# A graph layer on one core: gate scores read from PSUM, scatter sums of one set in one bank, and the low comparison on VectorE moved apart from the key comparison

**Profile.** The page is one execution under the profiler, slowest core; times in us unless marked ns, Lnnn a source line. Parts: engine busy times, 40 slices in busy tenths (PEclk is TensorE's granted clock), DMA queues, the critical chain, the costliest instruction groups (busy, mean ns, idle before and its releaser), DMA issues.

```text
span 2251.9 us, 53903 instructions
## 1 busy us (share of the span) xinstructions
PE 2057.1 (91%) x18202; PEld 1994.3 (89%) x18202; DVE 2015.9 (90%) x4413; ACT 1995.7 (89%) x6980; POOL 1659.9 (74%) x1578
## 2 busy tenths in 40 slices
PE   4536999999999999999999999999999999999997
PEld 3524999999999999999999999999999999999997
DVE  5966899999999999999999999999999999999984
ACT  1368999999999999999999999999999999999944
POOL 5575777777777777777777777777777777777770
PEclk8765999999999999999999999999999999999999
DMA  7862222222222222222222222222222222322255
GB/s 170 234 170 60 56 60 61 60 60 61 62 60 64 61 61 62 62 62 60 62 61 61 61 61 61 62 60 62 59 62 62 57 63 61 62 61 61 59 163 182
DMA packets 167472, 171.57 MB, mean 76 GB/s; under 512 B 79461, under 2 KB 131735, under 8 KB 166943
## 3 DMA queue, kind: packets, MB, share of 16 engines
q0 software_dynamic: 49856, 102.96, 20.8%
q1 hardware_dynamic: 114564, 61.63, 11.0%
q10 hardware_dynamic: 2776, 3.52, 0.7%
HBM read 141.32 MB, written 26.65 MB: 75 GB/s over the span
## 4 chain that ended last, share of the span: by engine, by line
ACT 55%; PE 19%; DVE 15%; issue 8%; DMA 2%; POOL 1%; ACTq 0%; DVEq 0%; SPq 0%
ACT big L910 43%; PE ps L1465 10%; ACT gate_ring L906 10%; DVE big L1209 5%; PE ps L1450 3%; PE ps L1460 2%; DVE gate_ring L1193 2%; DMA row_ring<-node_table,set_idx 1%; DVE key_hot L1179 1%; PE ps L1471 1%; PE ps L1472 1%; DVE lo_hot L1172 1%; DVE big L1138 1%; POOL row_ring L782 1%; ACT n_blk L915 1%
## 5 line engine op out<-in xcount | busy, mean ns | idle before, releaser
L782 POOL DMA_INDIRECT row_ring<-node_table,set_idx x1480 | 1571.3, 1062 | 477.1 <-issue 329.2
L910 ACT ACTIVATE big<-set_score,big 128x128 f32<-128x128 f32 x5096 | 1632.0, 393 | 82.6 <-PE ps L1465 82.6
L1465 PE MATMUL ps<-big 128*128 128x128 f32 x10192 | 1443.8, 281 | 0.0
L1465 PEld LDWEIGHTS ps<-big 128*128 128x128 f32 x10192 | 1261.4, 192 | 0.0
L1209 DVE TENSOR_TENSOR big<-ps,big 128x784 f32<-128x784 f32 x832 | 803.4, 966 | 7.8 <-ACT big L910 5.1
L1450 PE MATMUL ps<-gate_ring,row_ring 128*128 128x64 f32 x2960 | 534.9, 263 | 76.4 <-DVE gate_ring L1193 71.8
L1450 PEld LDWEIGHTS ps<-gate_ring,row_ring 128*128 128x128 f32 x2960 | 453.3, 193 | 123.8 <-DVE gate_ring L1193 111.2
L1193 DVE SCALAR_TENSOR_TENSOR gate_ring<-lane,set_rel,gate_ring 128x64 f32<-128x64 f32 x1480 | 415.0, 281 | 137.2 <-ACT gate_ring L906 131.3
L906 ACT ACTIVATE gate_ring<-set_win,row_ring 128x64 f32<-128x64 f32 x1480 | 491.7, 340 | 26.4 <-DMA row_ring<-node_table,set_idx 25.8
L1460 PE MATMUL ps<-key_hot,lo_hot 128*128 128x196 bf16 x3328 | 426.1, 251 | 14.5 <-DVE key_hot L1179 9.8
L1179 DVE TENSOR_TENSOR key_hot<-lane_key,set_key 128x1568 bf16<-128x1568 bf16 x416 | 402.7, 968 | 0.0
(11 more groups left out here) (129 smaller groups left out, 924.9 us busy)
## 6 DMA issues: line engine op xcount, KB each, us to landing
row_ring<-node_table,set_idx POOLq DMA_INDIRECT x1480
big<-in_x_dram SPq DMA_DIRECT2D x48, 256.0 KB, 4.9
h_blk<-hT_spill SPq DMA_DIRECT2D x97, 64.0 KB
node_table<-big SPq DMA_DIRECT2D x24, 258.0 KB
hT_spill<-big SPq DMA_DIRECT2D x24, 256.0 KB, 5.4
out_dram<-big SPq DMA_DIRECT2D x24, 256.0 KB
set_win<-dst_scores SPq DMA_DIRECT2D x148, 32.0 KB
set_score<-dst_scores SPq DMA_DIRECT2D x52, 64.0 KB
```

Of the source, the lines that this page charges most:

```text
L782: nc.gpsimd.indirect_dma_start(row_ring[:, t % ROWS_RING, :], None, table, bass.IndirectOffsetOnAxis(ap=set_idx[:, t // SET % 2, t % SET:t ...
L910: return nc.scalar.activation(a_buf[b % 2][:, h, :], set_score[:, b % 2, :], ACT.Sigmoid, bias=m_all[:, h, D:ROW])
L1465: return nc.tensor.matmul(ps[:, AM_BANK, 0:P], m_all[:, h, 0:D], a_buf[b % 2][:, h, :], start=h == 0, stop=h == HI - 1)
```

**Starting point.**

- time, median of 3 runs: 2254.96 us (2253.78 to 2255.19)
- profiled execution: 2253.67 us, its span 2251.9 us
- share of the span busy: PE, DVE, ACT, POOL: 91%, 90%, 89%, 74%
- chain of work that ended last: ACT 55%, PE 19%, DVE 15%, issue 8%
- largest lines of that chain: `dense_gate` on ACT 43%, `block_part` on PE 10%, `gate` on ACT 10%, `keep_pairs` on DVE 5%
- dense gates (ACT, 128x128): 5,096 of 393 ns
- sparse gates (ACT, 128x64): 1,480 of 340 ns
- gathers (POOL): 1,480 of 1,062 ns
- adding a group (DVE, 128x64): 218 ns each
- lo_hots (DVE): 416 of 685 ns

**Computes.**

```python
h = jnp.maximum(_layernorm(x, axis=-1), 0.0)
xs = h[src]
xd = h[dst]
att = jax.nn.sigmoid(xs @ W_att[:d] + xd @ W_att[d:] + b_att)
messages = (xs @ W_msg + b_msg) * att
aggregated = jax.ops.segment_sum(messages, dst, num_segments=num_nodes)
gi = aggregated @ W_ih.T + b_ih
gh = h @ W_hh.T + b_hh
...
r = jax.nn.sigmoid(i_r + h_r)
z = jax.nn.sigmoid(i_z + h_z)
n = jnp.tanh(i_n + r * h_n)
h_new = (1.0 - z) * n + z * h
...
return x + gamma * (h_new - mean) * jax.lax.rsqrt(var + BN_EPS) + beta
```

**Patch.** ScalarE copies the destination scores of a dense block (`keep_score`, 128x128) and of a group's window (`keep_window`, 128x64) from SBUF into PSUM bank 6, and `dense_gate` and `gate` read them there. The sums of the four groups of a set lie beside each other in one PSUM bank. VectorE adds all four at once (`add_set`), at the second tile of the next set, and TensorE issues the first two scatters of a set together with its third tile, after those additions. `lo_hots` moves from the third step of a beat of five to the first; `key_hots` stays at the fourth. The copies are placed between the gates in ScalarE's order.

```diff
--- before.py
+++ after.py
@@ -36,7 +36,7 @@
 PARTS = 36
 PARTS_AT = 3
 DENSE_AT = 7
-GROUP_LAG = 3
+SET_LAG = 2
 GRU_AT = (2, 10, 18, 26, 33)
 RZ_AT = (8, 16, 23, 32, 39)
 U_AT = (10, 18, 25, 34, 40)
@@ -70,7 +70,17 @@
 def groups_before(u, s):
-    return GROUPS if u == BLOCKS and s > LAST_TILES + GROUP_LAG else max(0, tiles_before(u, s) - GROUP_LAG - 1) // GROUP
+    if u == BLOCKS and s > LAST_TILES + SET_LAG:
+        return GROUPS
+    return GROUPS_S * (max(0, tiles_before(u, s) - SET_LAG) // SET)
+
+
+def scattered_at(t):
+
+    k, i = t // SET, t % SET
+    if k == 0 or i > 3:
+        return (t,)
+    return ((), (), (t - 2, t - 1), (t - 1, t))[i]
 def groups_needed(j):
@@ -314,7 +324,7 @@
         bn_all = sb("bn_all", [P, BLOCKS + STEPS, 6])
         ps = ctx.enter_context(nc.psum_tensor("ps", [P, 8, 512], F32))
-        AM_BANK, SP_BANK, GRU_BANK = 4, 5, 7
+        AM_BANK, SP_BANK, SCORE_BANK, GRU_BANK = 4, 5, 6, 7
         def ps_rows(b, j):
             return ps[:, 2 + 2 * b + j // 2, (j % 2) * 256:(j % 2) * 256 + WIDE]
@@ -327,6 +337,15 @@
             return ps[:, 2 * (q % 2):2 * (q % 2) + 2, :].rearrange("p b (t k) -> p (b t) k", t=2)[:, :, 0:KEYS].rearrange(
                 "p t (h w) -> p h t w", w=2)
+
+        def ps_window(g):
+            return ps[:, SP_BANK, (g % GROUPS_S) * WIN:(g % GROUPS_S + 1) * WIN]
+
+        def ps_score(b):
+            return ps[:, SCORE_BANK, (b % 2) * P:(b % 2 + 1) * P]
+
+        def ps_dst_scores(g):
+            return ps[:, SCORE_BANK, 2 * P + (g % GROUPS_S) * WIN:2 * P + (g % GROUPS_S + 1) * WIN]
         def turn_bank(e):
@@ -385,6 +404,8 @@
         set_loaded = sems("set_loaded", 2)
         keys_loaded = sems("keys_loaded", 2)
         score_loaded = sems("score_loaded", 2)
+        scores_kept = sem("scores_kept")
+        windows_kept = sem("windows_kept")
         gathered = sems("gathered", ROWS_RING)
         gates_ready = sem("gates_ready")
         masks_ready = sem("masks_ready")
@@ -644,7 +665,7 @@
                     sp.wait_ge(pairs_built, u * (2 * BEATS))
                     load_keys(u + 1)
                 if u + 2 < BLOCKS:
-                    sp.wait_ge(gates_dense, u + 1)
+                    sp.wait_ge(scores_kept, u + 1)
                     load_score(u + 2)
                 for s in range(STEPS_U):
                     t = tile_at(u, s)
@@ -660,7 +681,7 @@
                     for c in x_parts(u - 1, s) if u >= BLOCKS - 1 else ():
                         sp.wait_ge(block_parts, PARTS * (u - 1) + s - PARTS_AT + 1)
                         load_x_again(c)
-                    if u == BLOCKS and s == LAST_TILES + GROUP_LAG + 1:
+                    if u == BLOCKS and s == LAST_TILES + SET_LAG + 1:
                         sp.wait_ge(groups_added, GROUPS)
                         sp.dma_start(part(D0, P), hn_dram[:, 0:P]).then_inc(new_back, 16)
@@ -898,16 +919,29 @@
                     keep_edges(10)
+            def keep_score(b):
+
+                act.wait_ge(score_loaded[b % 2], 16 * (b // 2 + 1))
+                nc.scalar.copy(ps_score(b), set_score[:, b % 2, :]).then_inc(scores_kept, 1)
+
+            def keep_window(g):
+
+                if g % GROUPS_S == 0:
+                    set_ready(act, g // GROUPS_S)
+                nc.scalar.copy(ps_dst_scores(g), set_win[:, g // GROUPS_S % 2, g % GROUPS_S, :]).then_inc(windows_kept, 1)
+
             def gate(t):
                 wait_reuse(act, tiles_summed, t + 1 - GATES_RING)
-                if t % SET == 0:
-                    set_ready(act, t // SET)
+                if t % GROUP == 0:
+                    act.wait_ge(windows_kept, t // GROUP + 1)
                 act.wait_ge(gathered[t % ROWS_RING], 16 * (t // ROWS_RING + 1))
-                nc.scalar.activation(gate_ring[:, t % GATES_RING, :], set_win[:, t // SET % 2, t % SET // GROUP, :], ACT.Sigmoid,
+                nc.scalar.activation(gate_ring[:, t % GATES_RING, :], ps_dst_scores(t // GROUP), ACT.Sigmoid,
                                      bias=row_ring[:, t % ROWS_RING, D:ROW]).then_inc(gates_ready, 1)
+                if t % GROUP == 4 and t // GROUP + 1 < GROUPS:
+                    keep_window(t // GROUP + 1)
             def dense_gate(b, h):
-                return nc.scalar.activation(a_buf[b % 2][:, h, :], set_score[:, b % 2, :], ACT.Sigmoid, bias=m_all[:, h, D:ROW])
+                return nc.scalar.activation(a_buf[b % 2][:, h, :], ps_score(b), ACT.Sigmoid, bias=m_all[:, h, D:ROW])
             def gru_rz(k, w):
                 act.wait_ge(gru_summed, k + 1)
@@ -920,9 +954,12 @@
                 nc.scalar.activation(n_blk[:, 0:w], n_blk[:, 0:w], ACT.Tanh, bias=b_gates[:, 2:3]).then_inc(n_done, 1)
             keep_edges(11)
-            act.wait_ge(score_loaded[0], 16)
+            keep_score(0)
+            act.wait_ge(scores_kept, 1)
             act.wait_ge(sparse_stored, 32)
             for h in range(HI):
+                if h == HI - 6 * GATES_EARLY:
+                    keep_window(0)
                 if h == HI // 2:
                     cast_lo(0)
                     for e in range(12, TURNED):
@@ -944,9 +981,13 @@
                     if t is not None and t >= GATES_EARLY:
                         gate(t)
                     b, i = dense_at(u, s)
+                    if u == 0 and s == 4:
+                        keep_score(1)
+                    if 0 < b < BLOCKS - 1 and i == 20:
+                        keep_score(b + 1)
                     if 0 < b < BLOCKS and i < PARTS:
                         if i == 0:
-                            act.wait_ge(score_loaded[b % 2], 16 * (b // 2 + 1))
+                            act.wait_ge(scores_kept, b + 1)
                         if b > 1:
                             act.wait_ge(block_parts, (b - 2) * PARTS + (i + 1))
                         for h in slices_of(i, HI):
@@ -1195,10 +1236,16 @@
             def add_group(g, base):
-                dve.wait_ge(tiles_summed, g * GROUP + GROUP)
+                if g % GROUPS_S == 0:
+                    dve.wait_ge(tiles_summed, (g // GROUPS_S + 1) * SET)
                 wait_reuse(dve, groups_added, g)
                 window = agg[:, bass.ds(base, WIN)]
-                nc.vector.tensor_tensor(window, ps[:, SP_BANK + g % 2, 0:WIN], window, ALU.add).then_inc(groups_added, 1)
+                nc.vector.tensor_tensor(window, ps_window(g), window, ALU.add).then_inc(groups_added, 1)
+
+            def add_set(k):
+
+                for i, base in enumerate(group_bases(k * GROUPS_S, GROUPS_S, ENGINE.DVE)):
+                    add_group(k * GROUPS_S + i, base)
             def keep_pairs(b, q):
@@ -1236,7 +1283,6 @@
             keys_ready(dve, 0)
             lo_hots(0, 0)
             key_hots(0, 0)
-            bases = {}
             for u in range(UNITS):
                 builds = u < BLOCKS
                 for s in range(STEPS_U):
@@ -1245,23 +1291,20 @@
                     if t is not None:
                         if t % SET == 0:
                             set_ready(dve, t // SET)
-                            g = max(0, t // GROUP - 1)
-                            bases = dict(enumerate(group_bases(g, GROUPS_S - (t == 0), ENGINE.DVE), g))
+                        if t % SET == SET_LAG - 1 and t > SET:
+                            add_set(t // SET - 1)
                         mask(t)
-                        if t % GROUP == GROUP_LAG and t > GROUP:
-                            add_group(t // GROUP - 1, bases[t // GROUP - 1])
-                    if u == BLOCKS and s == LAST_TILES + GROUP_LAG:
-                        bases = dict(enumerate(group_bases(GROUPS - 1, 1, ENGINE.DVE), GROUPS - 1))
-                        add_group(GROUPS - 1, bases[GROUPS - 1])
+                    if u == BLOCKS and s == LAST_TILES + SET_LAG:
+                        add_set(SETS - 1)
                     if s == 1 and u > 1:
                         keep_block(u - 2)
                     if i == 1 and beat and builds:
                         keep_pairs(u, 2 * beat - 1)
                     if s == 1 and u:
                         keep_pairs(u - 1, 2 * BEATS - 1)
-                    if builds and i in (2, 3) and next_batch(u, beat):
+                    if builds and i in (0, 3) and next_batch(u, beat):
                         b, batch = next_batch(u, beat)
-                        if i == 2:
+                        if i == 0:
                             if batch == 0:
                                 keys_ready(dve, b)
                             wait_reuse(dve, pairs_built, u * (2 * BEATS) + 2 * beat)
@@ -1445,9 +1488,9 @@
             def scatter(t):
                 g = t // GROUP
                 pe.wait_ge(masks_ready, t + 1)
-                if t % GROUP == 0:
-                    wait_reuse(pe, groups_added, g - 1)
-                nc.tensor.matmul(ps[:, SP_BANK + g % 2, 0:WIN], row_ring[:, t % ROWS_RING, 0:D],
+                if t % SET == 0:
+                    wait_reuse(pe, groups_added, g)
```

(5 more changed lines are left out.)

**After the run.** The edit cost 4.6% of the run time.

The changed kernel takes 2360.87 us (median of 8 runs, 2352.69 to 2364.88) against 2255.08 us for the kernel before beside it: a ratio of 1.046, 95% interval 1.044 to 1.048. It is slower by 105.8 us; the profiled execution's span is 2357.6 us.

What follows compares the result with a forecast made beforehand. The prediction saw four engines nearly level, with ScalarE having least to spare, and bounded the gain by TensorE's idle time: about 65 us less 15 us for set additions, 50 us gained, giving 2205 us, range 2155 to 2248 us.

Steps and rivals of the forecast that it cites:

- 0.043 us per gate: ScalarE's gates: reading PSUM instead of SBUF brings the next 128x128 activation after 0.25 us, not 0.293; same assumed for sparse gates.
- 230 had been forecast: ScalarE, main stage: 283 us saved on 5,096 dense and 1,480 sparse gates, less about 50 us for copies.
- GpSimd needs 865 - 50 = 815 us, so it allows about 6%: GpSimd, main stage: without its ring waits it needs 815 of 865 us, allowing at most 115 us gain of some 2,000.
- The 50 us: GpSimd's waits for the ring in 865 us of the main stage, counted as slack: 50.0 us.
- The moved low comparison I count as nothing: VectorE: moving `lo_hots` to another step of the beat was given no cost or gain.
- 65 us of idle time on TensorE: TensorE, main stage: only 14 us idle in 430, 3.3%, limits the gain to about 65 us.
- the forecast's own way to a slower kernel: TensorE and VectorE already set the pace, ScalarE's relief gives nothing, set additions stall both: 2292 us; chance of slower 0.13.
- the forecast allowed 15 us: Set additions: VectorE waits for a set's last scatter and TensorE holds two scatters back, costing 15 us.
- the 37 us of the forecast's slower case: Each of 37 set additions stalls VectorE, then TensorE, by about 1 us, 37 us in all; chance of slower 0.13.

**Why the prediction was wrong.**

The main cause of the outcome is the moved low comparison, through GpSimd. With nothing but that move in the kernel before, it took 2345.19 us against 2253.29; with that move alone undone, the changed kernel took 2275.03 instead of 2360.87. And with every step in the order of the changed kernel but a tenth of the gathers left out, it took 2249.91 us, so it is the gathers and not the order of VectorE and TensorE that cost the time. The mean gather grew from 1.062 to 1.135 us, 108 us over 1,480 gathers, and the kernel got 106 us slower.

A gather that starts while one of the two bf16 comparisons runs on VectorE, with more than 0.13 us of it left, ends 0.82 us after that comparison instead of taking 0.944 us (467 of 481 in the changed kernel, 325 of 365 in the one before, where 34 more end 0.82 us after the key comparison that follows at once). With the comparisons back to back (0.11 us apart in the median) 365 gathers took more than 1.0 us, with 2.0 us between them 581, for 416 pairs of comparisons each. Of the 108 us, 32 come from gathers that start during a comparison (517 instead of 428), and 87 from gathers that start up to 0.15 us ahead of one and are still caught (115 instead of 4); the other gathers cost 11 us less. Why so many start just then in the new order was not tried.

The Trainium skill, "SBUF — State Buffer", section "Who interferes with whom", says that a VectorE instruction with two inputs in SBUF contends with a GpSimd instruction that reads SBUF, and that one with at most one SBUF input outside certain fast modes doesn't. The traces agree on both: both comparisons read two SBUF operands, and the gather reads its indices there; the product with the counts, which reads one of its inputs from PSUM, lasted as long, and the 421 gathers of the changed kernel that started during it had a median of 0.944 us. That it is the reading of the indices that is held up, no run shows.

- That ScalarE ended the stage before fits the runs, though none shows it by itself. It had 55% of the chain that ended last, and with a tenth of the gathers left out the old kernel took 2250.28 us, only 6 us less, and ScalarE kept half of the chain.
- That reading the scores from PSUM shortens each gate was right, and the size nearly so. The forecast had 0.043 us per gate; the distance between starts fell from 0.293 to 0.254 us for dense gates and from 0.239 to 0.207 for sparse ones (means of 800 to 1665 us, without the waits). With some 32 us for the copies that is about 214 us net, where 230 had been forecast. The Trainium skill, "VectorE: DVE Perf Modes", section "The TRN2 errata — SBUF-src ops pay a fixed extra latency per instruction", gives ScalarE a fixed 224 cycles from SBUF and 172 from PSUM at 1.2 GHz, which makes 43 ns less, an estimate from its figures; the old trace's 0.293 and 0.25 us agree, and the changed kernel's 39 and 32 ns are somewhat less.
- The step "GpSimd needs 865 - 50 = 815 us, so it allows about 6%" failed. The 50 us were 164 pieces of 0.3 us, and none was longer. That is the distance that stands between any two gathers, whatever releases the second one. GpSimd had no slack to speak of: 1,480 x (1.062 + 0.305) = 2,023 us, of the 2,048 us from the first gather's start at 148 us to the last one's end at 2,196, and the pauses that make up the rest lie mostly ahead of 250 us. Its rows were ahead of the gates by 5 to 7 us, so it wasn't yet what others waited for, but there was nothing to gain behind it. With the low comparison put back, ScalarE's relief turned into waiting for rows: 173.5 us in the run, where it had been 25.8.
- "The moved low comparison I count as nothing" failed, and turned the sign. Its 0.68 us on VectorE are unchanged; what changed is which gathers it and the key comparison meet. The forecast costed it on its own engine alone.
- The bound that the forecast went by, 65 us of idle time on TensorE, was never reached, and no run tests it. Nor do the runs exclude, for the part that remains with the comparison put back, the forecast's own way to a slower kernel: that TensorE and VectorE are at their limit, so that ScalarE's relief gives nothing. In that kernel they had 49% and 29% of the chain, ScalarE 5%.
- For the set-wise additions the forecast allowed 15 us. In the changed kernel VectorE was idle 22.2 us in all just before them, less than the 37 us of the forecast's slower case. With the comparison put back, the rest of the change together lost 21.7 us, no more than the 25 us by which the gathers had grown there (17 ns each). Why they are 17 ns longer wasn't tried by itself.

**What to carry to other kernels.**

An engine whose waits are all the same short length isn't waiting; add that length to its instructions and see whether they fill the stage. Before relieving the engine that ends a stage, check every other engine in this way, since a queue of finished work in front of the bottleneck hides one that is already full. And where GpSimd issues gathers without a pause, cost a move of a VectorE instruction with two SBUF inputs by the gathers that it will meet, not by its own time alone. Here two such instructions back to back delayed fewer gathers than the same two 2 us apart, in both kernels; other distances were not tried.

**What the runs showed of the hardware that was not expected.**

- A gather that starts during one of the comparisons ends 0.82 us after it, whatever was left of the comparison beyond 0.13 us (0.816 to 0.820 us in the means of the traces with whole gathers); one that starts just ahead of it either runs through in 0.94 us or is caught whole (1.77 us in the median behind the low comparison, 1.85 us behind the key comparison, in the changed kernel). There 106 of the 125 gathers that started 0.06 to 0.09 us ahead were caught, in the kernel before none of 21.
- The short mask on VectorE (0.28 us), which also reads two inputs from SBUF, does the same on a smaller scale: in the kernel before, 295 gathers started during one and met no comparison, and they ended 0.82 us after it in the median and took 0.967 us.
- Half the rows save little: 0.903 against 0.945 us in the median for 64 and 128 rows.
- Fewer gathers became longer ones: with a tenth left out of the changed kernel the mean rose from 1.135 to 1.202 us.
